# Raw inputs into two projections: centred weights, and the inverse deviation as a factor per token behind them

## The diff under test

The self and cross projections take x itself. The column means of the weights are subtracted from them once at the start (by a product with a matrix of 1/128), which removes the mean of the input; the inverse deviation becomes a factor per token, applied where the projections are taken out of PSUM: in the rotation, in the copy of the self values and with the query bias. The factor of 16 in the self weights moves from the values to the ones that add up the weights of the softmax. The feed-forward keeps its normalisation. The orders of GpSimd, ScalarE, TensorE and the DMA issues are laid out anew, mostly turned round within a step, with numbers of pairs shifted to match; the three late parts of the setup on VectorE come one step later.

```diff
     for h2 in range(2):
         for i in range(2):
-            ones[h2, :, i, 2 * i + h2] = 1
+            ones[h2, :, i, 2 * i + h2] = W_SCALE
     freq = np.float32(np.pi) ** (np.float32(1) - np.arange(0, DH, 2, dtype=np.float32) / np.float32(DH))
...
             def inverse_deviation(t):
                 if not 0 <= t.first < PAIRS + LAG_FFN:
                     return
                 pool.wait_ge(moments_ready, index(t, 1))
+                held = later(t, -2)
+                if held.live:
+                    pool.wait_ge(A.values_ready, index(held, 1))
+                held = later(t, -LAG_CROSS - 2)
+                if held.live:
+                    pool.wait_ge(cross_qk_ready, index(held, 1))
                 pool.tensor_tensor(var_eps[:], moments[:, t.u, :, 1], eps[:].broadcast_to([128, 3]), ALU.add).then_inc(var_ready, 1)
...
             @for_live_pairs
-            def normalize_cross(p):
-                if p.first >= 1:
-                    pool.wait_ge(B.inputs_turned, index(p))
-                t = later(p, LAG_CROSS)
-                pool.wait_ge(rstd_ready, index(t, 1))
-                pool.tensor_scalar(normed[1][:], x_of(p), moments[:, t.u, 1, 0:1], rstd[:, t.u, 1:2], ALU.subtract, ALU.mult).then_inc(normed_ready[1], 1)
-
-            @for_live_pairs
             def normalize_ffn(p):
                 t = later(p, LAG_FFN)
                 pool.wait_ge(rstd_ready, index(t, 1))
-                pool.tensor_scalar(normed[2][:], x_of(p), moments[:, t.u, 2, 0:1], rstd[:, t.u, 2:3], ALU.subtract, ALU.mult).then_inc(normed_ready[2], 1)
+                pool.tensor_scalar(ffn_normed[:], x_of(p), moments[:, t.u, 2, 0:1], rstd[:, t.u, 2:3], ALU.subtract, ALU.mult).then_inc(ffn_normed_ready, 1)
             @for_live_pairs
             def split_self(p):
-                pool.wait_ge(normed_ready[0], index(p, 1))
-                split_input(0, normed[0][:], A.inputs_turned, p)
+                if p.first == 0:
+                    pool.wait_ge(x_first_loaded, 16)
+                elif p.first == X_FIRST:
+                    pool.wait_ge(x_second_loaded, 16)
+                elif p.first == X_SECOND:
+                    pool.wait_ge(x_rest_loaded, 64)
+                split_input(0, x_of(p), A.inputs_turned, p)
             @for_live_pairs
             def split_ffn(p):
-                pool.wait_ge(normed_ready[2], index(p, 1))
-                split_input(1, normed[2][:], F.input_turned, p)
+                pool.wait_ge(ffn_normed_ready, index(p, 1))
+                split_input(1, ffn_normed[:], F.input_turned, p)
             @for_live_pairs
             def add_out_bias(p):
-                pool.wait_ge(normed_ready[1], index(p, 1))
+                pool.wait_ge(B.inputs_turned, index(p, 1))
+                pool.wait_ge(moments_ready, index(later(p, LAG_CROSS), 1))
                 pool.tensor_tensor(x_of(p), x_of(p), out_bias[:], ALU.add).then_inc(x_biased, 1)
...
             def step(at):
+                inverse_deviation(at(1))
+                normalize_ffn(at(7))
+                split_ffn(at(7))
+                split_max(B, at(5))
+                hidden_low(at(8))
+                cross_low(at(4))
+                add_rotation(at(1))
+                add_out_bias(at(5))
+                split_self(at(0))
                 split_low(at(1))
-                inverse_deviation(at(0))
                 split_max(A, at(2))
-                normalize_cross(at(3))
-                split_self(at(0))
-                normalize_ffn(at(6))
-                split_ffn(at(6))
-                split_max(B, at(4))
-                hidden_low(at(7))
-                add_out_bias(at(4))
-                cross_low(at(3))
-                add_rotation(at(0))
-
-            run(step, {4: lambda: pool.wait_ge(out_bias_ready, 1)})
+
+            run(step, {5: lambda: pool.wait_ge(out_bias_ready, 1)})
...
                     act.wait_ge(s.mixed_ready, index(p, -1))
                 v = s.lin[:, 2 * D:3 * D].rearrange("p (j i t d) -> p j i t d", i=2, t=2, d=DH)
+                scale = rstd[:, p.u, 0:1]
                 for b in range(2):
                     for t in range(2):
                         last = act.activation(s.values[SEQ * t:SEQ * (t + 1), p.u, 4 * b:4 * b + 4, 0:4:3, t * DH:(t + 1) * DH],
-                                              v[SEQ * b:SEQ * (b + 1), :, :, t, :], ACT.Copy, scale=1 / W_SCALE if s.causal else 1.0)
+                                              v[SEQ * b:SEQ * (b + 1), :, :, t, :], ACT.Copy, scale=scale[SEQ * b:SEQ * (b + 1)] if s.causal else W_SCALE)
                 last.then_inc(s.values_ready, 1)
...
             def step(at):
-                self_high(at(1))
-                turn_ffn_in(at(7))
-                take_stacked(B, at(4))
-                self_values(at(1))
-                ffn_tanh(at(7))
-                take_shift(A, at(2))
-                take_stacked(A, at(1))
-                turn_cross_in(at(3))
                 exponent(A, at(2))
...
                 cross_values(at(3))
                 exponent(B, at(4))
+                self_high(at(0))
+                turn_ffn_in(at(6))
+                take_stacked(B, at(3))
+                self_values(at(0))
+                ffn_tanh(at(6))
+                take_shift(A, at(1))
+                turn_cross_in(at(2))
+                take_stacked(A, at(0))
...
                 dve.drain()
                 if t.first >= 2:
-                    for n, lag in enumerate((0, LAG_CROSS, LAG_FFN)):
-                        q = later(t, -lag - 2)
-                        if q.live:
-                            dve.wait_ge(normed_ready[n], index(q, 1))
+                    dve.wait_ge(rstd_ready, index(t, -1))
+                q = later(t, -LAG_FFN - 2)
+                if q.live:
+                    dve.wait_ge(ffn_normed_ready, index(q, 1))
                 for n in range(3):
                     last = dve.bn_aggr(moments[:, t.u, n], stats[:, n])
                 last.then_inc(moments_ready, 1)
+            dve.memset(mean_rows[:], 1 / D).then_inc(mean_rows_ready, 1)
             done(dve.memset(stats[:], 1.0))
             dve.memset(A.max_wide[:], 0.0)
             done(dve.memset(B.max_wide[:], 0.0))
             dve.memset(B.slots[:].bitcast(F32), 0.0).then_inc(cross_slots_cleared, 1)
             dve.memset(B.key_diag[:].bitcast(F32), 0.0).then_inc(cross_cleared, 1)
             all_moments(pair_at(0))
-            def normalize(n, lag, p):
-                t = later(p, lag)
-                dve.wait_ge(rstd_ready, index(t, 1))
-                dve.tensor_scalar(normed[n][:], x_of(p), moments[:, t.u, n, 0:1], rstd[:, t.u, n:n + 1], ALU.subtract, ALU.mult).then_inc(normed_ready[n], 1)
-
             dve.wait_ge(act_setup, 1)
...
             dve.tensor_scalar(reduced[:], reduced[:], 3.1415925, -3.1415925, ALU.min, ALU.max).then_inc(angles_ready, 1)
             dve.wait_ge(self_loaded, 64)
+            dve.wait_ge(weights_averaged, 1)
+            done(dve.tensor_tensor(w_self, w_self, A.lin[:, 0:3 * D], ALU.subtract))
             done(dve.tensor_scalar(w_self16[:, 0], w_self, W_SCALE, None, ALU.mult))
             dve.scalar_tensor_tensor(w_self16[:, 1], w_self, W_SCALE, w_self16[:, 0], ALU.mult, ALU.subtract).then_inc(weights_split, 1)
-            normalize(0, 0, pair_at(0))
             dve.wait_ge(act_setup, 2)
...
             def add_up_out_bias():
                 dve.wait_ge(out_bias_projected, 1)
-                dve.tensor_tensor(out_bias[:], B.scores[:, 0, 0:D], biases[:, 2], ALU.add).then_inc(out_bias_ready, 1)
-
-            @for_live_pairs
-            def normalize_self(p):
-                if p.first >= 1:
-                    dve.wait_ge(split_done[0], index(p))
-                    normalize(0, 0, p)
+                done(dve.tensor_tensor(w_cross[:, 0:D], w_cross[:, 0:D], B.scores[:, 1, 0:D], ALU.subtract))
+                done(dve.tensor_tensor(out_bias[:], B.scores[:, 0, 0:D], biases[:, 2], ALU.add))
+                dve.sem_inc(out_bias_ready, 1)
             @for_live_pairs
             def rotate(p):
                 dve.wait_ge(A.qkv_ready, index(p, 1))
+                dve.wait_ge(rstd_ready, index(p, 1))
                 if p.first >= 1:
                     dve.wait_ge(A.rotated, index(p))
+                scale = rstd[:, p.u, 0:1]
                 qk = A.lin[:, 0:2 * D].rearrange("p (a n e) -> p a n e", a=2, e=2)
                 n = D // 2
                 full = [128, 2, n, 2]
                 ra = rot_a[:].rearrange("p (a n) e -> p a n e", a=2)
                 rb = rot_b[:].rearrange("p (a n) e -> p a n e", a=2)
-                dve.tensor_tensor(ra.rearrange("p a n e -> p a (n e)"), A.lin[:, 0:2 * D].rearrange("p (a m) -> p a m", a=2),
-                                  rot_cos[:].rearrange("p n e -> p (n e)").unsqueeze(1).broadcast_to([128, 2, D]), ALU.mult)
```

(63 more changed lines are left out.)

## The computation

```python
def _layernorm(x, axis=-1, eps=1e-05):
    m = jnp.mean(x, axis=axis, keepdims=True)
    v = jnp.var(x, axis=axis, keepdims=True)
    return (x - m) / jnp.sqrt(v + eps)
...
    x = x + _L0_attn_ref(_layernorm(x, axis=-1), L0_attn_Wqkv, L0_attn_Wo, ...)
    x = x + _L0_xattn_ref(_layernorm(x, axis=-1), ctx_1024, ctx_1024, L0_xattn_W_q, ...)
    x = x + _L0_ffn_ref(_layernorm(x, axis=-1), L0_ffn_w_gate, L0_ffn_w_up, L0_ffn_w_down)
...
        qkv = (x @ Wqkv.T).reshape(b, n, 3, H, dh)          # self attention
...
        qh = _split_heads(q @ W_q.T + b_q, bs)              # cross attention: q is the normed x
        kh = _split_heads(k @ W_k.T + b_k, bs)              # k and v are the context
        vh = _split_heads(v @ W_v.T + b_v, bs)
```

## Baseline

| what | value |
|---|---|
| time, median of 3 (lowest to highest) | 713.41 us (712.33 to 715.39) |
| profiled execution: its time, its span | 712.84 us, 711.1 us |
| TensorE matmul (PE) busy | 659.0 us, 93% |
| TensorE weight loads (PEld) busy | 547.4 us, 77% |
| VectorE (DVE) busy | 576.8 us, 81% |
| ScalarE (ACT) busy | 564.9 us, 79% |
| GpSimd (POOL) busy | 512.4 us, 72% |
| mean granted TensorE clock | 0.978 |

### One profiled run, no edit

One profiled execution on the slowest core, in us unless ns is written; L12 is line 12 of the kernel. 1 busy time (PEld: TensorE's weight loads), 2 busy tenths in 40 slices (PEclk: granted clock), 3 DMA queues, 4 the chain that ended last, 5 costly groups with the idle time before them and its releaser, 6 DMA issues.

```text
span 711.1 us, 43576 instructions
## 1 busy us (share of the span) xinstructions
PE 659.0 (93%) x18370; PEld 547.4 (77%) x18370; DVE 576.8 (81%) x1464; ACT 564.9 (79%) x1351; POOL 512.4 (72%) x983
## 2 busy tenths in 40 slices
PE   1678999999999999999999999999999999999863
PEld 0467888887888888888788888888888888888752
DVE  6447888888888888888888888888888888888742
ACT  4358888888888888988898889888888888888641
POOL 5346778777777777777777777778777777777642
PEclk9999999999999999999999999999999999999965
DMA  5433122222222222222222222222222222222100
GB/s 157 117 86 83 34 47 47 44 39 43 48 38 44 43 49 42 37 44 48 42 39 44 48 41 42 42 48 45 45 36 46 48 42 38 42 47 46 30 17 12
DMA packets 167762, 34.33 MB, mean 48 GB/s; under 512 B 142096, under 2 KB 167056, under 8 KB 167568
## 3 DMA queue, kind: packets, MB, share of 16 engines
q1 hardware_dynamic: 167136, 31.34, 22.3%
q10 hardware_dynamic: 432, 0.21, 0.1%
HBM read 10.53 MB, written 4.19 MB: 21 GB/s over the span
## 4 chain that ended last, share of the span: by engine, by line
PE 78%; ACT 5%; DMA 4%; SPq 4%; issue 3%; DVE 2%; POOL 2%; POOLq 0%; DVEq 0%; ACTq 0%
PE psum L808 66%; PE psum L862 7%; PE psum L814 3%; SPq L332 3%; DMA self_key_diag<-self_stacked 2%; DMA cross_key_diag<-cross_stacked 1%; ACT cross_probs L544 1%; ACT cross_values L509 1%; PE psum L830 1%; DMA w_int<-in_w_int 1%; PE psum L831 1%; ACT cross_stacked L552 1%; ACT cross_slots L497 1%; ACT self_slots L497 1%; POOL rstd L375 1%
## 5 line engine op out<-in xcount | busy, mean ns | idle before, releaser
L743 DVE TENSOR_REDUCE cross_max_wide<-psum 128x16 f32<-128x1024 f32 x64 | 78.4, 1225 | 36.3 <-PE psum L808 36.3
L397 POOL TENSOR_TENSOR self_slots<-rot,self_slots 128x256 f16<-128x256 f32 x64 | 43.2, 675 | 52.0 <-ACT self_slots L497 52.0
L743 DVE TENSOR_REDUCE self_max_wide<-psum 128x16 f32<-128x1024 f32 x64 | 78.2, 1222 | 2.5 <-PE psum L808 0.7
L552 ACT ACTIVATE self_stacked<-psum 128x1024 f16<-128x1024 f16 x64 | 65.5, 1023 | 17.0 <-PE psum L862 17.0
L544 ACT ACTIVATE cross_probs<-psum 128x1024 f32<-128x1024 f32 x64 | 65.5, 1024 | 5.0 <-PE psum L808 3.4
L544 ACT ACTIVATE self_probs<-psum 128x1024 f32<-128x1024 f32 x64 | 65.5, 1024 | 1.6 <-PE psum L808 1.4
L446 POOL TENSOR_TENSOR ffn_hidden<-ffn_hidden 128x384 f16<-128x384 f32 x64 | 58.5, 914 | 10.1 <-ACT ffn_hidden L568 10.1
L375 POOL TENSOR_TENSOR rstd<-var_eps,minus_half 128x3 f32<-128x3 f32 x70 | 61.6, 880 | 5.5
L552 ACT ACTIVATE cross_stacked<-psum 128x1024 f16<-128x1024 f16 x64 | 65.2, 1018 | 0.0
L748 DVE RECIPROCAL self_inv_sum<-psum 128x128 f32<-128x128 f32 x64 | 61.3, 957 | 4.7 <-PE psum L808 4.7
L385 POOL TENSOR_TENSOR rot<-rot_a,rot_b 128x256 f32<-128x256 f32 x64 | 46.5, 727 | 24.3 <-DVE rot_b L726 17.6
(11 more groups left out here) (131 smaller groups left out, 2017.9 us busy)
## 6 DMA issues: line engine op xcount, KB each, us to landing
self_key_diag<-self_stacked SPq DMA_DIRECT2D x256, 32.0 KB, 2.3
cross_key_diag<-cross_stacked SPq DMA_DIRECT2D x256, 32.0 KB, 2.0
context<-in_ctx SPq DMA_DIRECT2D x64, 64.0 KB, 2.9
out_x<-x_all SPq DMA_DIRECT2D x64, 64.0 KB, 3.0
x_all<-in_x SPq DMA_DIRECT2D x3, 896.0 KB, 5.5
x_all<-in_x SPq DMA_DIRECT2D x1, 832.0 KB, 5.0
w_int<-in_w_int SPq DMA_DIRECT2D x1, 576.0 KB, 6.4
w_both<-in_w_both SPq DMA_DIRECT2D x2, 256.0 KB, 4.3
```

The source lines that it names most:

```text
L397: pool.tensor_tensor(low_slots(A, p.u)[:, :, :, 0:DH], rot[:], high_slots(A, p.u)[:, :, :, 0:DH], ALU.subtract).then_inc(A.low_ready, 1)
L552: act.activation(s.stacked[:, p.u].rearrange("p a n -> p (a n)"), s.lin.bitcast(F16), ACT.Copy).then_inc(s.stacked_ready, 1)
L743: dve.tensor_reduce(s.neg_max, s.scores.rearrange("p b (h k) -> p (b h) k", k=SEQ), AX.X, ALU.max, negate=True).then_inc(s.max_ready, 1)
```

## Forecast, written ahead of the run

The prediction took TensorE to bound the body of the run. From 713.4 us it took about 2 for the body, about 4.5 for the head and 0.5 for the end, giving about 706.5 us, range 700 to 713.

## Timing with the edit

Run time went down by 1.4%.

The kernel takes 704.59 us (median of 4, 702.71 to 706.45) beside 714.40 us for the kernel before on the same chip (median of 4): a ratio of 0.986, with a 95% interval of 0.982 to 0.991. The profiled execution took 706.45 us, with a span of 704.6 us.

What follows compares the result with a forecast made beforehand.

Steps and rivals of the forecast that it cites:

- The body can win at most TensorE's idle share of 1.03%, and wins 1 to 3 us: Body of the run, TensorE full: at most some 5.8 us to win, 1 to 3 us expected as raw inputs skip normalisation.
- What GpSimd and VectorE drop is off the path and buys nothing there: Body: dropped normalisations of 798 ns (GpSimd) and 338 ns (VectorE) per pair lie mostly behind TensorE, so gain nothing.
- The head gives 3 to 6 us, less 0.5 us: Start of the run: moving VectorE's wait for late loads to step 2 wins 3 to 6 us; subtracting means costs 0.5.
- The end gives 0 to 1 us: End of the run: it keeps its feed-forward chain and was given a gain of 0 to 1 us.
- TensorE waits in every pair because gate_up lies behind the mix: Every pair: tanh on ScalarE delays the scores' shift, 0.1 us per pair, 6.4 us, giving 718 us; slower by over 0.5%: 0.10.

## Afterwards

### Why the prediction was right, and where it was not

**The main cause.** The transposes of the cross input moved into a stretch in which TensorE has to wait for VectorE anyway. From the start of the self maximum to the output projection of cross attention, VectorE's maximum, reciprocal and scaling take about 2.5 us in every step; before, TensorE's work there was just as long, and the stretch lasted 2.56 us. The new order makes that work 0.24 us shorter (weight sums and mix of cross attention side by side: 1.70 us for what took 1.94) and fills the room with the two transposes, 0.22 us, which stood behind the stretch. The per-token factor takes part of this back: ScalarE's longer copies of the self values now hold the stretch at 2.68 us. Together the regular step falls from 9.92 to 9.84 us. With the transposes and their copy on ScalarE put back behind the projection the step was 10.05 us, and the kernel took 1.002 of the time before on the same chip, against 0.986 for the change. None of the parts does it alone. The shorter work without the transposes left the step at 9.92 us (0.998 of the time before). The new mathematics in the old orders gave 10.05 us (1.002), the same step as with only the transposes and their copy put back, so the rest of the new orders, taken together, leaves the regular step as it is. The new order of TensorE with the old normalisation gave 10.77 us (1.063), since GpSimd's normalised input comes up to 0.9 us too late for that place; an earlier place for it on GpSimd wasn't tried.

**The total: 706.5 us forecast, 704.6 us measured,** inside the range of 700 to 713. In part this is luck: the gain of the head was forecast about twice too large, and those of the body and the end too small. The sum also takes 4.5 us for the head without the 0.5 us for subtracting the means; with it, it gives 706.9 us.

**"The body can win at most TensorE's idle share of 1.03%, and wins 1 to 3 us": the step that failed.** The size came out near: the shorter regular step is worth 5.5 us over 63 steps, and 2.8 us of it were left in the profiled runs, where irregular waits grew. The mechanism is another. The gain isn't out of idle time: after the change TensorE idles more (busy for 98.8% of the time from 100 to 600 us, against 99.1% before). Nor is it that raw inputs wait for no normalisation, as the new mathematics alone won nothing (1.002). A busy share bounds a gain only if the busy time itself is fixed. Here the same matmuls took 0.24 us less in another order, and VectorE's chain was as tight a limit as TensorE, which the busy share hid: with that order alone the step stayed at 9.92 us. From the start of the weight sums (tiles of 128*32) to the next group 0.46 us pass when it has the same tiles and 0.58 us when it has 128*128. The Trainium skill, "TensorEngine Tiling (Array Packing)", Key Properties, says that changing the tiling mode drains TensorE. The trace agrees in direction. That the tiling mode, and not the type of the data that changes with it, costs the 0.12 us wasn't tried.

**"What GpSimd and VectorE drop is off the path and buys nothing there": right as far as it went.** The new mathematics with the old orders took 1.002 (0.999 to 1.004) of the time before. What the step missed is that the dropped normalisation is what frees the transposes to move, and that the factor isn't free: a copy of the self values takes 307 ns with a factor per partition and 216 ns with a constant, four per step. With a constant on the kernel after the regular step was 9.74 us, 0.1 us less. The Trainium skill, "ScalarE: Activation LUTs", What ACT_TABLE_LOAD costs, gives about 93 ns for such a pointer operand. The rows show 91 ns.

**"The head gives 3 to 6 us, less 0.5 us": the right place, about half the size.** The first cross maximum starts at 48.97 us instead of 51.00, 2.0 us earlier. Putting the three late parts of the setup back one step cost 2.4 us in the trace, so their move is the head's gain. The 7 us that the chain showed behind w_int weren't all to be had: with the wait gone, the first self maximum starts at 22.83 us instead of 23.01, because the setup, ScalarE and TensorE of the first pairs take as long. Between before and after the gain shows at the second self maximum (33.74 us instead of 35.25), ahead of which VectorE before casts w_in and w_down (1.10 and 0.35 us). Subtracting the means from the self weights cost 0.56 us on VectorE.

**"The end gives 0 to 1 us":** it was 1.6 us shorter in the profiled runs, but nothing puts that down to the change. Its length goes with the granted clock: 29.1 us before at a mean of 0.51, 27.5 us after at 0.61, and 27.5 us at 0.61 as well for the kernel before with only mix and gate_up swapped, whose end is the old one. The new mathematics in the old orders had 29.9 us at 0.52. Why the clock stayed low for longer in some of the runs is open.

**"TensorE waits in every pair because gate_up lies behind the mix":** it didn't come. The wait that did come is another one, for the copies of the self values: the transposes of the self slots start at 117.24 us, right behind the copies' end at 115.83 + 1.27 = 117.10 us.

### What to carry to other kernels

When an engine is busy for 99% of a step, look for a second engine whose chain ends at the same instant: work taken from the first inside that chain's stretch gains nothing by itself (0.24 us less, the same step), while work from outside that is moved into the room gains about its length (0.21 us of step for 0.22 us of transposes). Weigh an algebraic change not by the work that it removes but by the orders that it makes possible, and time the order and the algebra apart. An operand per partition where a constant stood has a price on ScalarE, which counts once that engine's copies are waited for.

### What the runs showed of the hardware

TensorE's irregular waits, which the profile puts down to "issue" (no cause shown), came to 1.8 us between 100 and 640 us before and to 4.4 us after. They don't follow the step: with only mix and gate_up swapped they came to 4.6 us at the unchanged step of 9.92 us. The ten traces have 62 of them there, and tell two kinds apart.

Fifty-three, all those of the kernels before and after among them, fall only on places that lie a multiple of 256 instructions apart: counted over all instructions of TensorE in the trace, the number of the one behind the wait always leaves 193 when divided by 256. The queue that the page calls "instruction" (q8: 146 packets, 2.39 MB) brings one packet of 16 KB per 256 of these instructions, every 4.4 us, and each of the 53 waits ends 1.2 to 1.6 us behind the end of such a packet. So TensorE most likely waits there for its next block of instructions, up to 1.2 us at a time; no run varied it.

The other nine stand ahead of the cross transposes, and each ends 0.09 us behind the landing of a load of the context. Three came with the setup parts put back (3.2 us in all), and six with plain copies of the self values (6.1 us in all), about what the 0.1 us per step that those copies gave comes to over 63 steps. The reordering left this load little room: from 100 to 640 us it lands 16 us ahead of the transpose that needs it before the change (median), and 1.4 us ahead after it, at the least 0.2.
